# Selective scan: decay factors in two PSUM banks by turns, four scans of 512 columns a step

### Which function is being tuned?

```python
dt = jax.nn.softplus(dtr @ W_dt + b_dt)
A = -jnp.exp(A_log)
dA = jnp.exp(dt[..., None] * A)
dBx = (dt * xc)[..., None] * Bs[:, :, None, :]

def step(h, inp):
    dA_t, dBx_t, C_t = inp
    h = dA_t * h + dBx_t
    y = jnp.einsum('bdn,bn->bd', h, C_t)
    return (h, y)
```

### What does the change do?

dA moves from SBUF to PSUM: two banks of 512 columns each, chunk m in bank m % 2. The banks come from B and C, which had two each and have one each now. The scan of a step is four scans of 512 columns, each with its own wait for its Exp, and each starts from 0.0, so that column 0 is no longer zeroed by GpSimd, and GpSimd's wait for that falls away. ScalarE may fill a bank once the scan two chunks before is over. ScalarE's loop over the steps is written out, and it copies the row B of the next step between its second and third Exp. TensorE spreads C for step n and then adds up step n - 1, and spreads B for step n + 2 last. e1 gets an SBUF tile of its own. The output projection goes through the two dA banks.

```diff
-        dA = s.sb("dA", [P, 2, CC, T])
+        e1 = s.sb("e1", [P, CC, T])[:]
...
-        B_ps = [s.ps(f"B{k}", [P, T]) for k in range(2)]
-        C_ps = [s.ps(f"C{k}", [P, T]) for k in range(2)]
+        B_ps = s.ps("B", [P, T])
+        C_ps = s.ps("C", [P, T])
+        dA = [s.ps(f"dA{k}", [P, T]) for k in range(2)]
...
-                for k in range(2):
-                    last = nc.gpsimd.memset(dA[:, k, :, 0:1], 0.0)
-                last.then_inc(zero_ready, 1)
...
-                        pool.wait_ge(scanned, turn + (k + FREE - 1))
+                        pool.wait_ge(scanned, b * (NS * CC) + i * (2 * CC) + (k + FREE - 1) * CC)
...
-                    nc.scalar.activation(Bs[:, k, :], B_ps[k][:], ACT.Copy).then_inc(B_ready, 1)
-                    act.wait_ge(scanned, turn + (FREE - 1))
-                    act.sem_inc(passed, 1)
-                    for m in range(CC):
-                        last = nc.scalar.activation(dA[:, k, m, 1:], dt[:, m, 1:], ACT.Exp, scale=neg_a[:, m, ds(n, 1)])
-                    last.then_inc(dA_ready, 1)
+                    act.sem_inc(passed, 1)
+                    nc.scalar.activation(Bs[:, k, :], B_ps[:], ACT.Copy).then_inc(B_ready, 1)
+
+                def decay(n, turn_of_m, m):
+                    act.wait_ge(scanned, turn_of_m + (m - 1 + FREE * CC))
+                    act.sem_inc(passed, 1)
+                    nc.scalar.activation(dA[m % 2][:], dt[:, m, :], ACT.Exp, scale=neg_a[:, m, ds(n, 1)]).then_inc(dA_ready, 1)
+
+                def step(k, n, turn, turn_of_m, row=True, rows=True):
+                    for m in range(2):
+                        decay(n, turn_of_m, m)
+                    if row:
+                        spread_row(1 - k, turn + 1)
+                    for m in range(2, CC):
+                        decay(n, turn_of_m, m)
+                    if rows:
+                        pick_rows(k, n + 2, turn)
...
-                        dve.wait_ge(dA_ready, turn + (k + 1))
...
-                        nc.vector.tensor_tensor_scan(flat(h[:]), flat(dA[:, k]), flat(dBx[:, k]), 0.0, ALU.mult, ALU.add
-                                                     ).then_inc(scanned, 1)
+                        for m in range(CC):
+                            dve.wait_ge(dA_ready, scans + (k * CC + m + 1))
+                            nc.vector.tensor_tensor_scan(h[:, m, :], dA[m % 2][:], dBx[:, k, m, :], 0.0, ALU.mult, ALU.add
+                                                         ).then_inc(scanned, 1)
...
                     pe.wait_ge(hC_ready, turn + START)
-                    spread(1, 1 - k, turn + 1)
+                    spread(1, k, turn)
+                    add_up(1 - k, False)
                     if not last:
-                        pe.wait_ge(B_ready, turn + (1 + START))
+                        pe.wait_ge(B_ready, turn + (2 + START))
                         spread(0, k, turn + 2)
-                    add_up(1 - k, False)
```

More of the change, by code:

```diff
@@ L2350, in scan_channels @@
         hC = s.sb("hC", [P, 2, CC, T])
-        e1, e2 = dA[:, 0], dBx[:, 0]
-        gated = dBx[:, 1]
+        e2, gated = dBx[:, 0], dBx[:, 1]
         y_ps = [s.ps(f"y{k}", [P, T]) for k in range(CC)]
-        B_ps = [s.ps(f"B{k}", [P, T]) for k in range(2)]
-        C_ps = [s.ps(f"C{k}", [P, T]) for k in range(2)]
+        B_ps = s.ps("B", [P, T])
+        C_ps = s.ps("C", [P, T])
+        dA = [s.ps(f"dA{k}", [P, T]) for k in range(2)]
         loaded = s.sem("loaded")
@@ L2375, in scan_channels @@
         skip_ready = s.sem("skip_ready")
-        zero_ready = s.sem("zero_ready")
         pick_ready = s.sem("pick_ready")
@@ L2416, in _ @@
             with pool.Fori(0, B) as b:
-                pool.wait_ge(dt_ready, b + 1)
-                pool.sem_inc(passed, 1)
-                for k in range(2):
-                    last = nc.gpsimd.memset(dA[:, k, :, 0:1], 0.0)
-                last.then_inc(zero_ready, 1)
                 pool.wait_ge(dtx_ready, b + 1)
@@ L2459, in _ @@
                 act.wait_ge(dbc_ready, b + 1)
-                nc.scalar.activation(low_rank[:], B_ps[0][0:RANK, :], ACT.Copy).then_inc(rank_ready, 1)
-                nc.scalar.activation(whole[:], B_ps[0][0:LOW + DBC, :], ACT.Copy).then_inc(whole_ready, 1)
+                nc.scalar.activation(low_rank[:], B_ps[0:RANK, :], ACT.Copy).then_inc(rank_ready, 1)
+                nc.scalar.activation(whole[:], B_ps[0:LOW + DBC, :], ACT.Copy).then_inc(whole_ready, 1)
                 for m in range(CC):
@@ L2478, in pick_rows, with spread_row @@
                                          ).then_inc(pick_ready, 1)
-                def spread_and_decay(k, n, turn):
+                def spread_row(k, turn):
                     act.wait_ge(B_spread, turn + (1 + START))
                     act.wait_ge(dBx_ready, turn + (FREE - 1))
-                    nc.scalar.activation(Bs[:, k, :], B_ps[k][:], ACT.Copy).then_inc(B_ready, 1)
-                    act.wait_ge(scanned, turn + (FREE - 1))
                     act.sem_inc(passed, 1)
-                    for m in range(CC):
-                        last = nc.scalar.activation(dA[:, k, m, 1:], dt[:, m, 1:], ACT.Exp, scale=neg_a[:, m, ds(n, 1)])
-                    last.then_inc(dA_ready, 1)
+                    nc.scalar.activation(Bs[:, k, :], B_ps[:], ACT.Copy).then_inc(B_ready, 1)
[12 more added lines that the diff above has]
+                        pick_rows(k, n + 2, turn)
                 pick_rows(0, 0, None)
                 pick_rows(1, 1, None)
+                spread_row(0, b * NS)
                 act.wait_ge(dt_ready, b + 1)
                 act.sem_inc(passed, 1)
[L2494 to L2500, removed]
+                for n in range(NS):
+                    step(n % 2, n, b * NS + n, b * (NS * CC) + n * CC, row=(n + 1 < NS), rows=(n + 2 < NS))
                 sequence_end(act, b)
@@ L2504, in _ @@
         def _(dve):
-            dve.sem_inc(scanned, FREE)
+            dve.sem_inc(scanned, FREE * CC)
             dve.wait_ge(loaded, LOADS)
@@ L2529, in _ @@
                 nc.vector.tensor_copy(parts[0:LOW, :], whole[0:LOW, :])
-                nc.vector.tensor_tensor(parts[LOW:, :], B_ps[0][LOW:LOW + DBC, :], whole[LOW:, :].bitcast(F32), ALU.subtract
+                nc.vector.tensor_tensor(parts[LOW:, :], B_ps[LOW:LOW + DBC, :], whole[LOW:, :].bitcast(F32), ALU.subtract
                                         ).then_inc(parts_ready, 1)
@@ L2547, in _ @@
                 nc.vector.tensor_tensor(dtx[:], dt[:], xc[:], ALU.mult).then_inc(dtx_ready, 1)
-                dve.wait_ge(zero_ready, b + 1)
-                dve.sem_inc(passed, 1)
-                flat = lambda v: v.rearrange("p c t -> p (c t)")
                 with dve.Fori(0, NS // 2) as i:
@@ L2553, in _ @@
                         turn = b * NS + i * 2
-                        dve.wait_ge(dA_ready, turn + (k + 1))
+                        scans = b * (NS * CC) + i * (2 * CC)
                         dve.wait_ge(dBx_ready, turn + (k + FREE + 1))
                         dve.wait_ge(hC_ready, turn + (k + START))
-                        nc.vector.tensor_tensor_scan(flat(h[:]), flat(dA[:, k]), flat(dBx[:, k]), 0.0, ALU.mult, ALU.add
-                                                     ).then_inc(scanned, 1)
-                        dve.wait_ge(scanned, turn + (k + 1 + FREE))
+                        dve.sem_inc(passed, 1)
+                        for m in range(CC):
+                            dve.wait_ge(dA_ready, scans + (k * CC + m + 1))
+                            nc.vector.tensor_tensor_scan(h[:, m, :], dA[m % 2][:], dBx[:, k, m, :], 0.0, ALU.mult, ALU.add
+                                                         ).then_inc(scanned, 1)
+                        dve.wait_ge(scanned, scans + (k * CC + CC + FREE * CC))
                         dve.wait_ge(C_spread, turn + (k + 1 + START))
                         dve.wait_ge(summed, b * (NS + 1) + i * 2 + (k + START))
-                        nc.vector.tensor_tensor(hC[:, k], h[:], C_ps[k][:].unsqueeze(1).broadcast_to([P, CC, T]), ALU.mult
+                        nc.vector.tensor_tensor(hC[:, k], h[:], C_ps[:].unsqueeze(1).broadcast_to([P, CC, T]), ALU.mult
                                                 ).then_inc(hC_ready, 1)
@@ L2571, in _ @@
                     dve.wait_ge(out_ready, b * TB + (t + 1))
-                    nc.vector.tensor_tensor(row, row, B_ps[t % 2][:, 0:D], ALU.add).then_inc(added, 1)
+                    nc.vector.tensor_tensor(row, row, dA[t % 2][:, 0:D], ALU.add).then_inc(added, 1)
                 chain.close()
@@ L2591, in _ @@
                 for m in range(CC):
-                    last = nc.tensor.matmul(B_ps[0][0:LOW + DBC, :], wxp[:, m, :], xc[:, m, :], start=(m == 0),
+                    last = nc.tensor.matmul(B_ps[0:LOW + DBC, :], wxp[:, m, :], xc[:, m, :], start=(m == 0),
                                             stop=(m == CC - 1))
@@ L2605, in spread @@
                     pe.sem_inc(passed, 1)
```

(13 more changed lines are left out.)

### What does the profiler show before the change?

The page is one execution under the profiler, slowest core; times in us unless marked ns, Lnnn a source line. Parts: engine busy times, 40 slices in busy tenths (PEclk is TensorE's granted clock), DMA queues, the critical chain, the costliest instruction groups (busy, mean ns, idle before and its releaser), DMA issues. The chain is left out here.

```text
span 5842.8 us, 88606 instructions
## 1 busy us (share of the span) xinstructions
PE 5037.7 (86%) x37226; PEld 2878.5 (49%) x37226; DVE 3160.2 (54%) x5622; ACT 2194.6 (38%) x3487; POOL 985.7 (17%) x604
## 2 busy tenths in 40 slices
PE   6889996999999999998999946555627999999897
PEld 3478874666666666665444422222213333333365
DVE  5667763555555555553000067977855666666360
ACT  5734433444444444442111143444312444444421
POOL 0155542110110110000000023423431000000021
PEclk9999998999999999998999978787868999999898
DMA  2311101000000000001000000000001000000122
GB/s 83 130 61 53 47 32 42 6 9 26 6 9 26 6 9 20 6 6 81 0 0 0 0 27 0 0 0 0 0 5 37 1 12 1 12 1 1 53 76 100
DMA packets 45366, 143.96 MB, mean 25 GB/s; under 512 B 6928, under 2 KB 18768, under 8 KB 38240
## 3 DMA queue, kind: packets, MB, share of 16 engines
q1 hardware_dynamic: 43472, 134.55, 6.5%
q0 software_dynamic: 1536, 4.20, 0.2%
HBM read 102.69 MB, written 36.04 MB: 24 GB/s over the span
## 5 line engine op out<-in xcount | busy, mean ns | idle before, releaser
L1471 DVE CUSTOM_DVE_ANT_0 ma_prob<-ma_ring,ma_mask 128x400 f32<-128x400 f32 (+1 forms) x1024 | 527.4, 572 | 260.2 <-PE ma_ring L1575 260.2
L1913 DVE TENSOR_REDUCE fa_part<-fa_ring 128x1 f32<-128x512 f32 x768 | 490.4, 685 | 231.9 <-PE fa_ring L2047 159.8
L1869 ACT ACTIVATE fa_prob<-fa_ring 128x512 f32<-128x512 f32 (+1 forms) x832 | 441.0, 600 | 449.8 <-PE fa_ring L2047 365.7
L2027 PE MATMUL fa_ring<-fa_K,fa_Q 32*128 32x512 f32 (+1 forms) x2048 | 540.9, 546 | 2.1
L1484 DVE COPY ma_PT<-ma_ring 128x512 f32<-128x512 f32 x512 | 341.8, 688 | 287.4 <-PE ma_ring L1585 287.0
L2047 PE MATMUL fa_ring<-fa_Qm,fa_K 32*128 32x512 f32 (+1 forms) x1664 | 472.5, 634 | 0.8 <-DVE fa_Qm L1930 0.8
L1585 PE MATMUL ma_ring<-ident,ma_prob 128*128 128x128 f32 (+1 forms) x3328 | 462.1, 280 | 6.7 <-ACT ma_prob L1430 6.7
L1599 PE MATMUL ma_pv<-ma_PT,ma_V 128*64 128x256 f32 (+1 forms) x3328 | 457.8, 393 | 0.0
L2238 PE MATMUL ffn_mid<-ffn_hid,ffn_h 128*128 128x512 f32 x1024 | 441.5, 593 | 9.7 <-DVE ffn_hid L2204 6.3
L1585 PEld LDWEIGHTS ma_ring<-ident,ma_prob 128*128 128x128 f32 (+1 forms) x3328 | 357.0, 141 | 163.6 <-issue 105.1
L2557 DVE TENSOR_TENSOR_SCAN scan_h<-scan_dA,scan_dBx 128x2048 f32<-128x2048 f32 x64 | 407.7, 6371 | 26.5 <-POOL scan_dBx L2431 20.2
(11 more groups left out here) (379 smaller groups left out, 7784.0 us busy)
## 6 DMA issues: line engine op xcount, KB each, us to landing
gd_rows<-gp_tile SPq DMA_DIRECT2D x16, 1024.0 KB, 4.2
gd_c_vg<-gd_rows SPq DMA_DIRECT2D x16, 1024.0 KB
moe_w<-in_moe_w SPq DMA_DIRECT2D x16, 1024.0 KB, 7.1
ma_w<-in_ma_w SPq DMA_DIRECT2D x32, 384.0 KB, 3.1
gd_rows<-gp_gate SPq DMA_DIRECT2D x16, 512.0 KB, 5.1
gd_c_qk<-gd_rows SPq DMA_DIRECT2D x16, 512.0 KB
ffn_h<-in_ffn_h SPq DMA_DIRECT2D x2, 4096.0 KB, 22.7
ma_ctxT<-in_ctxT SPq DMA_DIRECT2D x4, 1601.0 KB, 6.7
```

Source lines behind the costliest of these rows:

```text
L1471: nc.vector.tensor_tensor_reduce(prob[:, u % 2, t, h, k0:k0 + width], bank("S", u, t, n, h)[:, 0:width], mask[:, b % 2, half * 2 + t, k0:k ...
L1869: nc.scalar.activation(prob[0:n, (u * KT + kt) % PROBS, j, :], bank("scores", u, kt, j)[0:n, :], ACT.Exp, scale=SCALE).then_inc(p_ready, 1)
L1913: ins = nc.vector.tensor_reduce(part[:, t, j, n:n + 1], src[:], AX, ALU.max)
L2027: last = nc.tensor.matmul(bank("chunk", u, i)[:, at * w:(at + 1) * w], Q[rows, b % 2, g, tile * P:(tile + 1) * P], K[rows, b % 2, g, k0:k0 ...
```

### How fast was the old version?

| | |
|---|---|
| median of 3 runs | 5837.71 us (5835.8 to 5841.47) |
| the profiled execution, its span | 5844.57 us, 5842.8 us |
| VectorE busy, 3472 to 3610 us (138 us of one batch's steps) | 129.71 us |
| GpSimd busy there | 62.96 us |
| ScalarE busy there | 53.75 us |
| TensorE matmul busy there | 82.92 us, at a mean granted clock of 0.83 |

### What was expected?

VectorE was taken to bound the steps: scans save 24 us a batch, handovers give back 5 us, net 19.5 us, or 78 us in four batches. So 5838 - 78 = 5760 us, range 5735 to 5802 us.

### Faster or slower?

The changed kernel took 5737.69 us, the median of 4 runs (5734.98 to 5740.13), against 5839.59 us for the kernel before (4 runs).

What follows compares the result with a forecast made beforehand.

Steps and rivals of the forecast that it cites:

- the product of h and C shows the way out: VectorE's product, one operand in PSUM, keeps 2.29 us under GpSimd; scans with dA in PSUM would not stall either.
- ScalarE keeps up: After a scan ends, ScalarE has 1.21 us for an Exp of 0.71 us and two semaphores, which suffices.
- the row B: B for the step after next waits behind TensorE's 6.20 us adding up; may sometimes hold ScalarE back, widening range upward.
- The price of four scans: Three more VectorE instructions a step, 0.14 us fixed cost each: four scans 4.86 us, plus three handovers of 0.1 us.
- The gaps around VectorE's product: On VectorE, scan and product follow each other with 0.1 to 0.3 us between them; no change in these was forecast.
- The strongest way to the other side: The scan stalls under GpSimd even from PSUM; only the price remains, 0.75 us a step: 5886 us; slower had 0.10.

### Why was the prediction right, and what was mis-sized?

**The main cause.** Before, a scan with both inputs in SBUF waited for GpSimd's product to end; with dA in PSUM it does not. The scans of a batch fell from 102.0 us to 73.0 us, in all 64 steps 116 us. Three runs show that this is the cause. With dA alone put back into SBUF in the changed kernel, the time rose from 5737.7 us to 5929.3 us. With GpSimd's product cut to a quarter in the kernel before, all scans fell to 4.42 us and the time to 5710.2 us. With the scan split in four in the kernel before, dA still in SBUF, the time was 1.0011 of it, so that the split gained nothing. And with dA put back into SBUF the four scans of a step take 4.57 us, as from PSUM, in the one step of a batch that has no GpSimd product beside it.

The Trainium skill, page "SBUF — State Buffer", section "Who interferes with whom", says that a VectorE instruction with two SBUF inputs contends with a GpSimd instruction that reads SBUF, that the ports the two share are an exclusive lock and the order of issue decides who blocks, and that a VectorE instruction with at most one SBUF input, the 2-port performance modes left aside, does not contend. By that rule both the stall and its end were to be expected, and the traces agree: with dA in SBUF 3.28 us of overlap cost 3.13 us, and in PSUM 3.27 us of overlap cost nothing.

**That the product of h and C shows the way out: right.** The prediction read from the trace that VectorE's own product, one input in SBUF and one in PSUM, keeps its 2.29 us under GpSimd, and concluded that the scan would do the same. It did: its 256 instructions lie between 1195 and 1225 ns.

**That ScalarE keeps up: right.** The prediction set an Exp of 0.71 us against the 1.21 us of one scan. An Exp took 0.69 us, and the scans waited for none of them; the only waits of the scans in the profile are for GpSimd's first product of a batch, 5.5 us, and for VectorE's own product. The prediction also feared that the row B, which TensorE now spreads after its adding up, would hold ScalarE back. ScalarE did wait for it (6.3 us in the first batch), but this stayed off the path. So did ScalarE's written-out loop: 28 table loads of 1.28 us at the copy of B became 4 at the Exp, on an engine that waits 222.7 us for scans.

**The price of four scans: mis-sized.** The prediction gave four scans 4.86 us and their three handovers 0.3 us, 5.16 us a step. They took 4.57 us. Each is recorded as 1.20 us, but four in 4.57 us begin about 1.12 us apart ((4.57 - 1.20) / 3): by the records the next one begins before the one ahead is out. Against the 4.42 us of an undisturbed long scan the three more instructions cost 0.15 us a step, not 0.74 us. That is 0.59 us a step, 38 us over 64 steps, more gain than was forecast.

**The gaps around VectorE's product: left out.** The prediction kept the gaps of before. The wait from product to first scan rose from 0.10 us to 0.21 or 0.31 us, and every second wait from scan to product from 0.28 us to 0.40 us. VectorE's idle time in a batch's steps grew by 3.5 us, 14 us in all. The two errors together, 38 - 14 = 24 us, account for the 22 us by which the time was forecast too high. That the time lies in the predicted range, 2.7 us above its lower end of 5735 us, is in part luck: with the first error alone it would have come out near 5722 us (5760 - 38). What makes these gaps longer is not shown. With dA alone put back in SBUF they are the same (0.21 and 0.31 us), so it isn't PSUM; with the split alone they are as before (0.10 and 0.28 us), so it isn't the split by itself. The rest of the change, the waits and signals of each scan and the new order of TensorE and ScalarE, was not taken apart.

**The strongest way to the other side: ruled out.** The prediction named as the strongest way to a slower kernel that the scan stalls under GpSimd even from PSUM, with 5886 us. It does not: under 3.27 us of overlap the four scans take 4.57 us. The run with dA in SBUF, split and order as changed, shows what a stall costs there: 5929.3 us, because GpSimd's product now begins 1.4 us into VectorE's product and lies over 3.3 us of the scans in place of 1.95 us. The split and the new order without PSUM are thus a loss of 1.4% against the kernel before; PSUM turns it into a gain.

### What carries over to other kernels?

Where a VectorE instruction has a wide range of durations at one shape, set its start beside GpSimd's instructions: if the excess is about the overlap (here 3.13 us for 3.28 us), suspect that it is blocked, and try moving one of its two inputs to PSUM. Here that freed it, and the four short instructions in place of a long one cost only 0.15 us. Compare with an instruction in the same trace that already reads one input from PSUM under the same GpSimd work, and look at the one instance that runs without GpSimd. Price instructions that follow each other on VectorE, where none reads what the one ahead wrote, by the distance of their starts (here 1.12 us) and not by their recorded durations (1.20 us).

### What did the runs show of the hardware that was not expected?

The block goes by who comes first, in both directions. A scan that met a running GpSimd product took up to 8.71 us where 4.42 us is its own time; a GpSimd product that met a running scan took 4.82 us where 1.27 us is its own time, and the scan was not slowed at all (4.43 us).

Only the instruction that meets the block is long. With four scans a step and dA in SBUF the longest took 5.12 us and the median 1.19 us, so a median hides a stall that the longest shows.

A scan of 512 columns with one input in PSUM takes 1197 ns in the median, with both in SBUF 1193 ns, and four in a row take 4.57 us from either place where GpSimd is out of the way. The place of dA costs next to nothing by itself.
